# Turning normalized tiles by transposing DMA transfers in place of TensorE and ScalarE

## The edit

For batches 1 to 3, ScalarE's queue issues one transposing DMA transfer for each tile, from `xft[t]` to its place in `xnT`; TensorE's eight transposes, the PSUM bank and ScalarE's copy remain for batch 0 alone. Four semaphores take turns, one for each group of four tiles in the order of t: a transfer waits until the one before it on its semaphore has landed. The first transfer of a batch waits for the last gate and up products of the batch before. `fold` waits for its four transfers, and the first `gu` of a batch for all of them.

```diff
@@ -349,7 +349,7 @@
 
         for s in ORDER:
             k, r = s[0], s[1:]
-            if k == "turn":
+            if k == "turn" and r[0] == 0:
                 spare(s, (A, s))
             elif k == "dft":
                 for i in range(4):
@@ -662,7 +662,7 @@
     def _(e):
         for s in ORDER:
             k = s[0]
-            if k == "turn":
+            if k == "turn" and s[1] == 0:
                 b, t = s[1:]
                 if s == ("turn", 0, 0):
                     e.wait_ge(C["const"].sem, C["const"].at("identb"))
@@ -754,7 +754,11 @@
                 if tq == 0:
                     e.wait_ge(C[("gc%d" if casts(b, half, hc) else "gu%d") % place].sem, C[("gc%d" if casts(b, half, hc) else "gu%d") % place].at(s))
                 if (half, hc, tq) == (0, 0, 0):
-                    e.wait_ge(A.sem, A.at(("turn", b, 15)))
+                    if b:
+                        for q in range(4):
+                            e.wait_ge(C["xt%d" % q].sem, C["xt%d" % q].at(("turn", b, 4 * q + 3)))
+                    else:
+                        e.wait_ge(A.sem, A.at(("turn", b, 15)))
                 for i in range(2):
                     w = free(e, s, i)
                     for c in range(8):
@@ -905,7 +909,11 @@
             elif k == "fold":
                 b, i = s[1:]
                 q0, q3, q1, q2 = (xft[i + 4 * j] for j in range(4))
-                e.wait_ge(T.sem, T.at(("turn", b, 12 + i)))
+                if b:
+                    for q in range(4):
+                        e.wait_ge(C["xt%d" % q].sem, C["xt%d" % q].at(("turn", b, 4 * q + i)))
+                else:
+                    e.wait_ge(T.sem, T.at(("turn", b, 12 + i)))
                 if b and i == 0:
                     e.wait_ge(A.sem, A.at(("norm", b, 15)))
                 own()
@@ -921,7 +929,8 @@
                 own()
                 if i == 3:
                     e.tensor_add(q2, fold_t[2], q2)
-                    e.wait_ge(A.sem, A.at(("turn", b, 12)))
+                    if b == 0:
+                        e.wait_ge(A.sem, A.at(("turn", b, 12)))
                     e.tensor_add(a0.unsqueeze(2), xnT[:, :, 0:1], xnT[:, :, 512:513])
                     e.tensor_sub(c0.unsqueeze(2), xnT[:, :, 0:1], xnT[:, :, 512:513])
                     e.tensor_sub(d0.unsqueeze(2), xnT[:, :, 1024:1025],
@@ -1131,6 +1140,16 @@
                 if b == 0:
                     A.tab[("norm0", ln[0])] = A.n
                 ln[0] += 1
+            elif k == "turn" and s[1]:
+
+                b, t = s[1:]
+                c = C["xt%d" % (t // 4)]
+                if t == 0:
+                    e.wait_ge(T.sem, T.at((("gu", b - 1, 1, 23, 1), 1)))
+                    e.wait_ge(A.sem, A.at(("norm", b, 15)))
+                if t % 4:
+                    e.wait_ge(c.sem, c.at(("turn", b, t - 1)))
+                e.dma_start_transpose(out=xnT[:, :, t * 128:(t + 1) * 128], in_=xft[t]).then_inc(c.sem, c.tick(s))
             elif k == "turn":
                 t = s[2]
                 e.wait_ge(T.sem, T.at(s))
```

More of the change, by code:

```diff
@@ L1259 @@
           "xs0", "xs1", "xs2", "xs3", "xs4", "xs5", "xs6", "xs7", "xo0", "xo1", "xo2", "xo3", "xo4", "xo5", "xo6", "xo7",
-          "sit", "wq0", "wq1", "wq2", "wq3", "wq4", "wq5", "wq6", "wq7", "wo", "brow", "row0", "row1", "row2", "row3", "row4", "sel0", "sel1", "sel2", "wp0", "wp1", "wps0", "wps1",
+          "sit", "wq0", "wq1", "wq2", "wq3", "wq4", "wq5", "wq6", "wq7", "wo", "brow", "row0", "row1", "row2", "row3", "row4", "sel0", "sel1", "sel2", "wp0", "wp1", "wps0", "wps1", "xt0", "xt1", "xt2", "xt3",
           "cos0", "cos1", "cos2"])
```

## The computation

```python
def reference(query, ...):                 # x: 32 x 2048 x 1024, float32
    xn = _layernorm(x, axis=-1)
    # attention: q, k, v of xn, their spectra over the 2048 tokens,
    # top 64 frequencies of each head, softmax over them, inverse transform, @ Wo + bo
    # feed-forward, hidden size 3072, integer weights times 1/127:
    gate = jnp.einsum('bsd,hd->bsh', x, wg)
    up = jnp.einsum('bsd,hd->bsh', x, wu)
    h = jax.nn.silu(gate) * up
    return jnp.einsum('bsh,dh->bsd', h, wd)
    ...
    x = x + attention(xn) + ffn(xn)
```

## The kernel as it stood

| | before |
|---|---|
| median of the runs | 2812.91 us |
| the profiled execution's own time | 2809.7 us |
| its span, the slowest core | 2808.1 us |
| spans of the cores | 2793.4 to 2808.1 us |
| TensorE busy | 2705.8 us (96%) |
| VectorE, ScalarE, GpSimd busy | 944.8, 627.3, 223.1 us |
| chain that ended last: TensorE, DMA, VectorE | 89%, 6%, 2% |
| DMA, mean over the span | 144 GB/s |

### One profiled run, no edit

The page is one execution under the profiler, slowest core; times in us unless marked ns, Lnnn a source line. Parts: engine busy times, 40 slices in busy tenths (PEclk is TensorE's granted clock), DMA queues, the critical chain, the costliest instruction groups (busy, mean ns, idle before and its releaser), DMA issues.

```text
span 2808.1 us, 37336 instructions; the slowest of 8 cores (2793.4 to 2808.1 us)
## 1 busy us (share of the span) xinstructions
PE 2705.8 (96%) x13296; PEld 1224.3 (44%) x13296; DVE 944.8 (34%) x1561; ACT 627.3 (22%) x1004; POOL 223.1 (8%) x469
## 2 busy tenths in 40 slices
PE   2999999999999799999999999999999999999999
PEld 1444444444444344444444444444444444444443
DVE  6363212333437021233343713133344462212212
ACT  4332300222142220022214232012212423101100
POOL 3002100210000110011000020001100011000000
PEclk9999999999999999999999999999999999999999
DMA  6868655675523864643552152553455133362245
GB/s 166 127 102 157 150 158 173 169 173 191 158 73 94 207 198 141 196 136 130 179 168 71 67 186 93 199 176 129 161 169 145 41 133 135 122 222 80 75 143 173
DMA packets 129945, 404.87 MB, mean 144 GB/s; under 512 B 15579, under 2 KB 15708, under 8 KB 128934
## 3 DMA queue, kind: packets, MB, share of 16 engines
q1 hardware_dynamic: 78350, 250.79, 27.5%
q0 software_dynamic: 23760, 90.85, 16.9%
q10 hardware_dynamic: 27656, 60.84, 5.8%
HBM read 402.81 MB, written 67.12 MB: 167 GB/s over the span
## 4 chain that ended last, share of the span: by engine, by line
PE 89%; DMA 6%; DVE 2%; issue 1%; POOL 0%; ACT 0%; DVEq 0%; POOLq 0%; SPq 0%; ACTq 0%
PE bank L761 43%; PE bank L778 22%; PE bank L716 8%; PE bank L685 4%; PE bank L794 4%; DMA xf<-wp 2%; DMA wd_t<-wd_s 2%; PE bank L820 2%; DMA wp_s<-xf 1%; PE bank L672 1%; PE bank L782 1%; PE bank L796 1%; PE bank L699 1%; DMA xf<-wp_s 1%; PE bank L863 1%
## 5 line engine op out<-in xcount | busy, mean ns | idle before, releaser
L761 PE MATMUL bank<-xnT,gu_t 128*128 128x512 bf16 x6144 | 1348.8, 379 | 0.0
L761 PEld LDWEIGHTS bank<-xnT,gu_t 128*128 128x128 bf16 x6144 | 595.9, 98 | 712.6 <-issue 9.5
L778 PE MATMUL bank<-wd_t,hreg 128*128 128x512 bf16 x3072 | 690.2, 379 | 3.7 <-DMA wd_t<-wd_s 3.4
L1073 DVE TENSOR_TENSOR hreg<-silu_t,bank 128x512 bf16<-128x512 bf16 x384 | 260.8, 686 | 921.2 <-PE bank L761 659.6
L1197 ACT ACTIVATE silu_t<-bank 128x512 bf16<-128x512 f32 x384 | 223.0, 594 | 1002.6 <-PE bank L761 998.1
L778 PEld LDWEIGHTS bank<-wd_t,hreg 128*128 128x128 bf16 x3072 | 289.5, 98 | 357.9 <-issue 33.1
L1081 DVE TENSOR_TENSOR stg<-stg,bank 128x512 f32<-128x512 f32 x128 | 82.3, 684 | 515.0 <-PE bank L796 515.0
L716 PE MATMUL bank<-wqet,hreg 128*128 128x512 bf16 x1024 | 226.9, 379 | 0.9 <-issue 0.9
L716 PEld LDWEIGHTS bank<-wqet,hreg 128*128 128x128 bf16 x1024 | 98.4, 98 | 115.5 <-issue 3.2
L1129 ACT ACTIVATE xf<-stg,sm 128x1024 bf16<-128x1024 f32 x64 | 79.4, 1243 | 281.5 <-POOL sm L582 281.4
L685 PE MATMUL bank<-gu_t,xf 128*128 128x512 bf16 x512 | 116.4, 383 | 6.3 <-DVE sm L927 6.1
(11 more groups left out here) (146 smaller groups left out, 1193.4 us busy)
## 6 DMA issues: line engine op xcount, KB each, us to landing
wd_t<-wd_s SPq DMA_DIRECT2D x192, 512.0 KB, 4.4
gu_t<-gu_s SPq DMA_DIRECT2D x132, 512.0 KB, 4.5
stg<-x SPq DMA_DIRECT2D x64, 512.0 KB, 4.3
stg<-x SPq DMA_DIRECT2D x128, 256.0 KB, 5.2
out<-stg ACTq DMA_DIRECT2D x128, 256.0 KB, 5.0
gu_t<-gu POOLq DMA_DIRECT2D x60, 512.0 KB, 7.9
xf<-wp POOLq DMA_DIRECT2D x16, 768.0 KB, 10.7
gu_s<-gu_t ACTq DMA_DIRECT2D x24, 512.0 KB, 3.9
```

Of the source, the lines that this page charges most:

```text
L761: m = e.matmul(bank[w][:, :], gus[place][:, i, c, :], xnT[:, c, half * 1024 + tq * 512:half * 1024 + tq * 512 + 512], start=(c == 0), stop ...
L778: m = e.matmul(bank[w][:, :], hT[:, 4 * j + h, t * 128:(t + 1) * 128], wds[place][:, h, :], start=(j == 0 and h == 0), stop=(j == 5 and h ...
L1073: e.tensor_mul(hT[:, hc, tq * 512:(tq + 1) * 512], silu[tq % 2], bank[bk(s, 1)][:, :]).then_inc(V.sem, V.tick(s))
```

## On the chip

Run time went up by 0.76%.

The changed kernel takes 2836.2 us (median of 6 executions), the kernel before 2816.6 us (median of its 6, the three of the table above among them). Every comparison here leaves out the executions in which one die ran at a lower clock throughout; without them the medians are 2835.7 us (of 5) and 2814.4 us (of 4). Their ratio is 1.0076, with a 95% interval of 1.0040 to 1.0113: slower, by about 21 us. The profiled execution of the changed kernel, of 2824.8 us, is the shortest of its five.

A forecast was written before the change was run, and what follows sets the result against it. TensorE, busy for 90.00 of 90 us in the second down stage of batches 0 to 2, was taken as the bound. 2812.9 - 21 (turns removed) + 12 (bursts) = 2804 us, between 2789 and 2930 us.

The forecast's parts named there:

- within 2%: The prediction's middle outcome, a time within 2% of the kernel before, given a chance of 0.68.
- The gain: Second down stage of batches 0 to 2: 48 turns of 0.44 us removed from TensorE's path, 21 us.
- the 12 us given back: Second down stages: bursts of four transfers delay weight loads and folds, 1 us for each of 12 bursts.
- The size of the traffic: Sixteen 256 KB transfers per batch, SBUF to SBUF, 2.2 us each from a weight load's 4.4, 35 us per batch.
- the rival that let transposing transfers run at a third of the loads' rate: Second down stages: sixteen of 6.6 us, TensorE waits about 59 us per batch, 2969 us; slower by over 2%: 0.30.
- the 47 us that were free: DMA engines per batch: busy for 58 of 105 us, so 47 us were free for the added transfers.
- the two steps: Second down stages: weight loads are issued about two steps of 3.9 us ahead; a 9 us burst delays them.

## Afterwards

### Why the prediction was wrong

The prediction was a gain of 21 us from taking the turns off TensorE, less 12 us for delayed weight loads: 2804 us, faster. The kernel became slower by about 21 us (2835.7 against 2814.4 us in the median). The range, up to 2930 us, held the time, and within 2% was what it held likeliest; the direction did not hold.

**The gain was sized right.** It was put at 0.44 us for each of 48 turns, 21 us. Each of the three down stages in which turns were made took 111.0 us before. With the change such a stage takes 103.9 us where TensorE waits for nothing: 7.1 us less, or 21.3 us in three stages.

**The step that failed is the 12 us given back, "1 us for each of the 12 bursts" of four transfers.** On the slowest core of the profiled execution the three stages took 350.5 us. Three undisturbed ones would be 3 x 103.9 = 311.7 us, so 38.8 us were given back, 3.2 us a burst. Of these, 24.1 us are waits of TensorE for down weights. The rest is TensorE being busy for longer with the same products: 112.0, 104.2 and 109.7 us in place of 103.8 us each, 14.5 us in all, at granted clocks of 0.92, 1.00 and 0.94. In the mean of the eight cores 26.6 us were given back, 2.2 us a burst, which alone is more than the gain; the other 12 us are what the slowest core lost beyond the mean.

The prediction named the mechanism, bursts that delay the weight loads and the folds, but no row stood behind its 1 us. It took a transposing transfer for a plain one: with plain copies of the same bytes the stages came to 104.5 us in the mean, which is 1.8 us given back in three stages. And it left out both the clock and that the slowest of eight unevenly hit cores sets the time.

**The size of the traffic came out about right, by luck.** A tile was put at 2.2 us of the DMA engines, which is half of the 4.4 us after which a weight load lands. A landing time is not engine time. The packets of SyncE's loads took 51 us of all 16 DMA engines for 15.21 MB in one stage of the kernel before, about 0.9 us for the bytes of a tile; a tile's packets took 1.23 us as a plain copy and 2.37 us (1.73 to 4.09 us by stage) when transposed beside these loads. So the rival that let transposing transfers run at a third of the loads' rate had the ratio nearly right in engine time, but not its price: sixteen tiles took 38 us of the 47 us that were free, not 106 us. Only in the worst stage did they take more than that, 65 us, and TensorE waited for 15 us there, not for 59 us.

**The main cause** is that several transposing transfers in flight and the loads of the down weights hold each other up. In the worst stage, of 127.1 us, the loads landed after 9.7 us in place of 4.1, which is more than the two steps (about 7 us) by which they are issued ahead; TensorE waited, and then ran at half clock. Three changes show it:

- With the loads of the down weights left out of these stages, all of them took 103.8 or 103.9 us (one execution, of 2796.5 us), and the transposing transfers landed after 4.6 us in place of 11.0: without these loads nothing is lost. In the changed kernel itself 137 of the 151 us that TensorE waited in the 24 stages were for late weights, and nearly all others for VectorE, whose folds wait for the transfers.
- With the same bytes in the same 256-byte pieces as plain copies, the kernel took 0.9938 (0.9922 to 0.9955) of the time before: traffic alone does not do it.
- With the transposing transfers one at a time it took 0.9956 (0.9937 to 0.9974) of the time before, about 2800 us: a transposing transfer alone does not do it either.

A fourth points the same way without deciding it: with up to eight in flight in place of four it took 2842 to 2876 us, 1.0155 (1.0055 to 1.0254) of the time before, and the stages lengthened in the mean from 106.6 (one) over 112.8 (four) to 116.6 us (eight).

The Trainium skill's page "Advanced Engine Details and Errata", section "X-Bar Transpose (TRN2)", says that "TRN2 transpose DMAs are as fast as regular DMAs". This case's traces disagree beside other traffic: with four in flight a transposing transfer landed after 11.0 us and a plain copy of the same pieces after 8.4 us, in the median on the slowest core of each kernel, and its packets took 2.37 against 1.23 us of the engines. The measurement decides.

The Trainium skill's page "DMA: Bandwidth & Descriptors", section "Issuing engines are not separate DMA queues", says that transfers issued from different engines run on the same 16 DMA engines and interleave there. The trace agrees: with the transposing transfers on ScalarE's queue, loads on SyncE's queue landed after 9.7 us in place of 4.1 in the worst stage.

What stays open: how and where the packets hold one another up. One at a time also spreads the transfers over the stage, so number and spacing are not fully apart; the run with eight in flight speaks for the number, but its interval overlaps that of four. Nor is the number shown apart from how full the engines were: what packets took adds up to a share of 0.88 to 1.07 of the 16 engines in the stages with four in flight, 0.83 to 0.94 with one and 0.74 to 0.78 with plain copies. Why cores and stages are hit so unevenly is not shown either.

### What to carry to other kernels

In this kernel work moved to idle DMA engines was paid for in the latency of the loads that feed TensorE. It pays to compare the landing time under the new traffic with the distance by which a load is issued ahead (9.7 us against about 7 us here), and to add to a wait of some microseconds the slower products behind it: here 24.1 us of waits came with 14.5 us of them. The transposing transfers next to such loads were best kept to one in flight; that single wait turned this change from 0.8% slower to 0.4% faster. Where eight cores run the same program, add up the worst core's waits, not the mean: 38.8 against 26.6 us here.

### What the runs showed of the hardware that was not expected

- One transposing transfer of 128 x 1024 bf16 moves as 1,024 packets of 256 bytes (and 32 of 4 bytes). Its issue took 1.24 us of ScalarE's queue with one in flight, and up to 7.9 us with four in flight beside weight loads, on the slowest core of each kernel.
- The same program hits cores and stages very unevenly: 103.9 to 127.1 us for the same stage work, where the kernel before took 111.0 us each time.
- Left-out work can bring waits of its own: with no turning and no added transfer the stages of one execution still took 105.8 us in the mean and not 103.9, and TensorE waited for weights there, which landed no sooner than before.
- In the worst stage TensorE's clock fell behind long waits: after 3.36 and 6.83 us of waiting the next step ran at a granted clock of 0.55 and 0.57, while after 1.35 us the next products took their full-clock time.
- The packets of SyncE's queue, most of them the delayed weight loads', took only about a tenth more engine time in the worst stage (57 us of all 16 DMA engines, 51 us before), while the loads landed after 9.7 us in place of 4.1.
